# Sixteen steps dealt out anew, routing weights spread by DMA, and the readout put behind both scans

**Trace summary.** How to read it: one execution, slowest core, us unless ns; L and a number is a source line. 1 busy time by engine, 2 the same in 40 slices (tenths; PEclk the granted TensorE clock), 3 DMA queues, 4 the chain that set the end, 5 groups by cost and what they waited for, 6 DMA issues and landing times.

```text
span 1613.9 us, 31443 instructions
## 1 busy us (share of the span) xinstructions
PE 1361.8 (84%) x11380; PEld 1188.0 (74%) x11380; DVE 1289.8 (80%) x2871; ACT 941.3 (58%) x2014; POOL 1267.1 (79%) x638
## 2 busy tenths in 40 slices
PE   2345859898998989898998999898898989999997
PEld 1334848778787877878787787878787787878885
DVE  3867888889888888888888898988888888889530
ACT  2666556574757566574756657575756657474212
POOL 3998878897988887998888899788888799786011
PEclk9955979999999999999999999999999999999998
DMA  4231312131130213113130313113021311210101
GB/s 156 89 144 41 131 42 106 41 119 67 40 146 28 119 41 146 41 72 114 41 145 2 145 41 119 67 40 146 33 114 41 145 41 75 98 40 2 40 1 39
DMA packets 40794, 125.02 MB, mean 77 GB/s; under 512 B 6145, under 2 KB 23746, under 8 KB 32194
## 3 DMA queue, kind: packets, MB, share of 16 engines
q1 hardware_dynamic: 40642, 123.03, 20.2%
HBM read 80.03 MB, written 8.91 MB: 55 GB/s over the span
## 4 chain that ended last, share of the span: by engine, by line
PE 56%; DVE 18%; ACT 12%; issue 8%; POOL 4%; DMA 1%; SPq 0%; DVEq 0%; ACTq 0%; POOLq 0%
PE mb L1114 25%; PE mb L1146 12%; DVE h L875 8%; PE hT L1102 8%; ACT ytmp L601 4%; DVE acc L919 3%; PE mb L1123 3%; PE mb L1218 2%; POOL v L482 2%; POOL yside L494 2%; ACT mixT L616 2%; ACT abar L587 2%; PE mb L1252 1%; PE mb L1244 1%; PE mb L1156 1%
## 5 line engine op out<-in xcount | busy, mean ns | idle before, releaser
L875 DVE TENSOR_TENSOR_SCAN h<-abar,v 128x512 f32<-128x512 f32 x512 | 620.1, 1215 | 10.3 <-POOL v L482 10.3
L587 ACT ACTIVATE abar<-dt,negA 128x512 f32<-128x512 f32 x480 | 333.8, 696 | 400.6 <-DVE h L875 400.4
L1114 PE MATMUL mb<-whi,xhi 128*128 128x192 f16 x2048 | 517.4, 253 | 20.2 <-ACT acc L643 15.3
L494 POOL TENSOR_TENSOR yside<-yside,ytmp 128x768 f32<-128x768 f32 x224 | 410.4, 1832 | 155.7 <-ACT ytmp L601 155.3
L482 POOL TENSOR_TENSOR v<-u,bb 128x1024 f32<-128x1024 f32 x224 | 531.0, 2375 | 0.0
L1114 PE MATMUL mb<-wlo,xhi 128*128 128x192 f16 x2048 | 516.5, 252 | 0.0
L1114 PE MATMUL mb<-whi,xlo 128*128 128x192 f16 x2048 | 516.0, 252 | 0.0
L1102 PE MATMUL hT<-ident,h 128*128 128x128 f32 x2048 | 296.9, 291 | 148.4 <-ACT ytmp L601 97.1
L919 DVE SCALAR_TENSOR_TENSOR acc<-mb,rws,acc 128x192 f32<-128x192 f32 x896 | 315.5, 412 | 125.6 <-PE mb L1114 116.5
L1102 PEld LDWEIGHTS hT<-ident,h 128*128 128x128 f32 x2048 | 246.4, 150 | 187.2 <-DVE h L875 150.9
L601 ACT ACTIVATE ytmp<-hT,ccur 128x256 f32<-128x256 f32 x624 | 248.9, 465 | 49.5 <-PE hT L1102 27.8
(11 more groups left out here) (134 smaller groups left out, 1410.4 us busy)
## 6 DMA issues: line engine op xcount, KB each, us to landing
bb<-b_rows SPq DMA_DIRECT2D x64, 1024.0 KB, 6.0
xt<-x_dram SPq DMA_DIRECT2D x16, 512.0 KB, 5.2
dt<-dt_next SPq DMA_DIRECT2D x16, 512.0 KB, 2.9
u<-u_next SPq DMA_DIRECT2D x16, 512.0 KB, 4.1
late<-x2a SPq DMA_DIRECT2D x16, 512.0 KB, 2.9
late<-late SPq DMA_DIRECT2D x16, 512.0 KB, 4.1
out_dram<-outt SPq DMA_DIRECT2D x16, 512.0 KB, 3.0
late<-Wqkv_dram SPq DMA_DIRECT2D x1, 3072.0 KB, 11.2
```

Source lines behind the costliest of these rows:

```text
L494: g.tensor_tensor(yside[:], y_next[:, 1:4, :] if n == 0 else yside[:], ytmp[:, n % 2], ALU.add).then_inc(added_c, 1)
L587: a.activation(abar[half][:], src[:, half, :], ACT.Exp, scale=negA[:, half, n:n + 1]).then_inc(abar_done, 1)
L875: w.tensor_tensor_scan(h[:, n % 2, half, :], abar[half][:], v[:, n % 4, half, :], 0.0, ALU.mult, ALU.add).then_inc(scan_done, 1)
L1114: ins = m.matmul(dst, s[:, c, t * P:(t + 1) * P], wt[:, c, e * QKV:(e + 1) * QKV], start=j == 0, stop=j == len(parts) - 1)
```

**Timings so far.**

| what | value |
|---|---|
| time, median of 3 runs (lowest, highest) | 1615.97 us (1611.72, 1617.48) |
| profiled execution: its time, its span | 1615.82 us, 1613.9 us |
| TensorE matmul, busy | 1361.8 us, 84% |
| VectorE, busy | 1289.8 us, 80% |
| GpSimd, busy | 1267.1 us, 79% |
| ScalarE, busy | 941.3 us, 58% |
| moved by DMA | 125.02 MB, 77 GB/s |

**Reference program.**

```python
def scan_layer(x):                      # on layernorm(x), added to x
    xp = einsum('bld,kd->blk', x, W_x)  # 64 low-rank + 16 B + 16 C
    dt = softplus(einsum('blr,dr->bld', xp[..., :64], W_dt) + b_dt)
    A = -exp(A_log)
    # for each token:
    h = exp(dt[:, :, None] * A) * h + dt[:, :, None] * B[:, None, :] * x[:, :, None]
    y = einsum('bdn,bn->bd', h, C)
    return y + x * D_param

def attention_layer(x):                 # on layernorm(x), added to x
    logits = normalize(x) @ normalize(sim) - sigmoid(gates)
    # positive logits count; if a token has none, its two largest do
    rw = softmax(where(mask > 0, relu(logits), -inf))          # [b, t, 16]
    q, k, v = (einsum('bte,bted->btd', rw, einsum('btc,ecd->bted', x, W))
               for W in (q_proj, k_proj, v_proj))              # head of 64
    attn = softmax(causal(q @ k.T / 8)) @ v
    mixed = attn[:, :, None, :] * rw[..., None]                # [b, t, 16, 64]
    return einsum('bted,edc->btc', mixed, o_proj)
```

**Change tried.** The steps of the experts, the gating, the late experts' combines and the output tiles are dealt out anew; `xhi` and `xlo` become double buffers. The statistics of x are taken in step 13 of an earlier iteration, and x is loaded earlier. VectorE makes both scans of a state and then reads out the state before. The attention product is now formed transposed, with v laid twice side by side, so its result stands as channels by tokens (two copies of 64 rows). The routing weights, divided by the softmax sum, are turned by TensorE, stored to DRAM as 16 rows and spread by four DMAs of 64 partitions each; GpSimd multiplies the two straight into `mixT`. The eight transposes of each token tile and their copies are gone. The scores carry the factor and the sign in q, so that one reduction by minimum gives the bias of the exponential. Increments of a semaphore that nobody waits for (`stand`) are gone.

```diff
-EXPERTS_AT = {7: [0, 1], 8: [2], 9: [3], 10: [4], 11: [5, 6], 12: [7], 13: [8, 9], 14: [10, 11], 15: [12, 13]}
-LATE_AT = {0: [14], 3: [15]}
+EXPERTS_AT = {6: [0], 7: [1], 8: [2], 9: [3], 10: [4], 11: [5], 12: [6, 7], 13: [8], 14: [9, 10], 15: [11, 12]}
+LATE_AT = {0: [13], 2: [14], 3: [15]}
+LATE_COMBINE_AT = {1: [13], 2: [14], 3: [15]}
...
-TURN_AT = {0: 0, 1: 1, 3: 2, 5: 3}
-OUT_AT = {1: 0, 2: 1, 4: 2, 6: 3}
+MIX_AT = {2: 2, 3: 3}
+OUT_AT = {0: 0, 1: 1, 4: 2, 5: 3}
...
         # VectorE, step n
                     if "scan" in on:
                         scan(i, n, 0)
+                    if "scan" in on:
+                        scan(i, n, 1)
                     if reads:
                         readout(j, m, 0)
-                    if "scan" in on:
-                        scan(i, n, 1)
                     if reads and m not in OFF:
                         readout(j, m, 1)
...
-                    for e in LATE_AT.get(n, []) if "attend" in on else []:
-                        combine(i, e)
+                    for e in LATE_COMBINE_AT.get(n, []) if "attend" in on else []:
+                        combine(i, e)
...
+                    if n == 13 and -1 <= i < NB - 2:
+                        input_stats(i + 2)
...
         # GpSimd, mix_heads
-                g.tensor_tensor(mix[:, t % 2], at[:, t, :].unsqueeze(1).broadcast_to([P, NE, HD]),
-                                rwn[:, t, :].unsqueeze(2).broadcast_to([P, NE, HD]),
-                                ALU.mult).then_inc(mixed, 1)
+                if t % 2 == 0:
+                    pool.wait_ge(rw_spread[t // 2], (b + 1) * 32)
+                g.tensor_tensor(mixT[:, t % 2], atT[:, t * P:(t + 1) * P].unsqueeze(1).broadcast_to([P, KO, P]),
+                                spread_rw[:, t // 2, :, t % 2 * P:(t % 2 + 1) * P], ALU.mult).then_inc(mixed, 1)
...
         # DMA queue
+                if "attend" in on:
+                    wait_read(e, i, "rw")
...
+                    e.dma_start(rw_rows, rwT[:]).then_inc(rw_stored, 16)
+                    wait(e, rw_stored, (i - 1) * 16)
+                    for k in range(2):
+                        wait_filled(e, i, "pv" if k else "pt23")
+                        for odd in range(2):
+                            rows = rw_rows.rearrange("(j h) t -> h j t", h=2)[odd][:, k * 2 * P:(k + 1) * 2 * P]
+                            e.dma_start(spread_rw[odd * HD:(odd + 1) * HD, k],
+                                        rows.partition_broadcast(HD)).then_inc(rw_spread[k], 16)
...
         # TensorE
-            def turn_mix(i, t):
-                pe.wait_ge(mixed, (i - 3) * T + t + 1)
-                for k in range(2):
...
-                        ins = m.transpose(shared(what)[:, c * P:(c + 1) * P],
-                                          mix[:, t % 2, e:e + 2, :].rearrange("p e d -> p (e d)"), ident[:])
...
+                            turn(i, "rw", [rwn[:, t, :] for t in range(T)])
...
-                            for t in range(T):
-                                for j in range(t + 1):
-                                    ins = m.matmul(shared("pv")[:, t * HD:(t + 1) * HD], pt[:, j, t * P:(t + 1) * P],
-                                                   qkv[:, j, 2 * HD:3 * HD], start=j == 0, stop=j == t)
+                            for j in range(T):
+                                ins = m.matmul(shared("pv")[:, j * P:L],
+                                               vv[:, j].rearrange("p h d -> p (h d)"), pt[:, j, j * P:L], start=j == 0, stop=j == T - 1)
```

More of the change, by code:

```diff
@@ L66, in steps_of @@
             uses += [(f"e{e}.{k}", "attend", n) for k in range(2)]
-        uses += {3: [("xh.0", "project", n), ("xh.1", "project", n)], 5: [("logit", "project", 7)]}.get(n, [])
+        uses += {2: [("xh.0", "project", n), ("xh.1", "project", n)], 4: [("logit", "project", 6)]}.get(n, [])
         uses += {5: [("q", "attend", n), ("k", "attend", n)], 6: [("s0", "attend", n), ("s1", "attend", n)],
-                 8: [("s2", "attend", n), ("s3", "attend", n)], 11: [("pt1", "attend", n), ("pt0", "attend", n)],
+                 8: [("s2", "attend", n), ("s3", "attend", n)],
+                 11: [("rw", "attend", n), ("pt1", "attend", n), ("pt0", "attend", n)],
                  12: [("pt23", "attend", n)], 13: [("pv", "attend", n)]}.get(n, [])
-        if n in TURN_AT:
-            uses += [(f"mix{TURN_AT[n]}.{k}", "output", n) for k in range(2)]
         if n in OUT_AT:
@@ L130 @@
 ACT_SPLIT = ["hi0", "hi1", "hi2", "hi3"]
-VEC_STAT = ["stats", "aggr", "eps", "quot", "recip", "half", "corr", "rsq"]
+VEC_STAT = ["aggr", "eps", "quot", "recip", "half", "corr", "rsq"]
 ACT_STAT = ["ln", "y0"]
@@ L225, in scan_attention_kernel @@
         x2a = sb("x2a", [P, T, D])
[L226 to L227 removed]
+        xhi = sb("xhi", [P, 2, CH, L], F16)
+        xlo = sb("xlo", [P, 2, CH, L], F16)
         top8 = sb("top8", [P, T, 8])
@@ L241, in scan_attention_kernel @@
         x2c = late[:, 2 * T * L + T * D:].rearrange("p (t c) -> p t c", t=T)
-        mix = late[:, 0:2 * NE * HD].rearrange("p (k e d) -> p k e d", k=2, e=NE)
+        spread_rw = late[:, 0:2 * T * L].rearrange("p (k j c) -> p k j c", k=2, j=KO)
+        rw_rows = nc.dram_tensor("rw_rows", (NE, L), F32, kind="Internal").ap()
         wraw = late[:, 0:CH * NE * QKV].rearrange("p (h c) -> p h c", h=CH)
@@ L253, in scan_attention_kernel @@
         rwn = sb("rwn", [P, T, NE])
-        at = sb("at", [P, T, HD])
+        rwT = sb("rwT", [NE, L])
+        atT = sb("atT", [P, L])
+        vv = sb("vv", [P, T, 2, HD])
         mixT = sb("mixT", [P, 2, KO, P])
@@ L287, in scan_attention_kernel @@
         rw_kept, rwn_done = sem("rw_kept"), sem("rwn_done")
+        rw_stored, rw_spread = sem("rw_stored"), [sem(f"rw_spread{k}") for k in range(2)]
+        v_twice = sem("v_twice")
         mixed = sem("mixed")
-        passed = sem("passed")
         mb_full = [sem(f"mb{k}_full") for k in range(BANKS)]
@@ L403, in one @@
                     spread(-1, 1)
[L404 to L408, removed]
                 if isinstance(i, int) and i == 0:
@@ L442, in one @@
                     wait_read(e, i, "dtl")
-                    stand(e)
                     for g in range(NS // BG):
                         wait(e, b_spread[g], (i + 1) * 16)
-                        stand(e)
                     e.dma_start(b_rows, dtl[RANK:RANK + NS, :]).then_inc(b_kept, 16)
                     wait(e, b_kept, (i + 2) * 16)
-                    for g in range(NS // BG if not isinstance(i, int) or i >= 0 else 1):
-                        spread(i, g)
+                    spread(i, 0)
+                    if i + 2 < NB:
+                        e.wait_ge(pool_prep, step(POOL_PREP, "yinit", i + 1))
+                        load_x(i + 2)
+                    for g in range(1, NS // BG - 1 if i >= 0 else 1):
+                        spread(i, g)
+                if "attend" in on:
+                    wait_read(e, i, "rw")
+                    for k in range(2):
+                        wait(e, rw_spread[k], (i - 2) * 32)
+                    e.dma_start(rw_rows, rwT[:]).then_inc(rw_stored, 16)
+                    wait(e, rw_stored, (i - 1) * 16)
+                    for k in range(2):
+                        wait_filled(e, i, "pv" if k else "pt23")
[3 more added lines that the diff above has]
+                                        rows.partition_broadcast(HD)).then_inc(rw_spread[k], 16)
+                if "prepare" in on and (not isinstance(i, int) or i >= 0):
+                    spread(i, NS // BG - 1)
             iterations(e, one)
@@ L467, in _ @@
                             pattern=[[-1, P]], channel_multiplier=1).then_inc(pool_const, 1)
-            g.affine_select(out=causal[:], in_=causal[:], compare_op=ALU.is_ge, fill=MASKED, base=0,
+            g.affine_select(out=causal[:], in_=causal[:], compare_op=ALU.is_ge, fill=-MASKED, base=0,
                             pattern=[[-1, P]], channel_multiplier=1).then_inc(pool_const, 1)
@@ L519, in one @@
                             add_c(i, n - 2)
-                    if "output" in on and n in (1, 2):
-                        mix_heads(i, i - 3, n + 1)
+                    if "output" in on and n in MIX_AT:
+                        mix_heads(i, i - 3, MIX_AT[n])
                     if isinstance(i, int) and i == -1 and n == 12:
@@ L537, in one @@
                             g.tensor_tensor(y_next[:], y_next[:], xt[:], ALU.add).then_inc(pool_prep, 1)
-                        if n == 13:
+                        if n == 12:
                             dt_ready(pool, i + 1)
                             if "scan" in on:
-                                stand(pool)
                                 wait(pool, u_moved, (i + 1) * 16)
@@ L550, in one @@
                             b_times_u(i + 1, n - 14, u_next)
+                    if "attend" in on and n == 10:
+                        wait(pool, vec_att, step(VEC_ATT, "rinv", i - 2))
```

(83 more changed lines are left out.)

45 lines of the change are left out of this document (16 added, 29 removed).

**After the run.** Run time went up by 2.4%.

The changed kernel takes 1653.64 us (median of four runs, 1653.53 to 1654.91) beside 1615.41 us for the kernel before, a ratio of 1.0241 with a 95% interval of 1.0221 to 1.0261: 38 us slower, where some 75 us faster were forecast.

What follows compares the result with a forecast made beforehand. No engine alone was taken to set the time; a batch was TensorE's queue plus a few stops, with GpSimd bounding any gain at about 13%. 1616 - 50 (TensorE) - 25 (VectorE) gave about 1540 us, range 1490 to 1590.

Steps and rivals of the forecast that it cites:

- TensorE's queue plus a few stops: Steady batches: TensorE's queue, busy 91 of 100 us, plus a few stops, most around the change of batch, make a batch.
- 50 us off the queue: TensorE: 512 transposes of mixed heads go, 56 to 75 us; four narrow ones per batch return, some 7 us; net about 50.
- the 56% share of the chain: TensorE's part of the chain that ended last in the kernel before, beside VectorE's 18% and ScalarE's 12%.
- VectorE's row at the change of batch: Statistics of x (1.31 us) and combine (1.30 us) move out: up to 2.6 us on 15 boundaries, 39 us, 25 counted.
- Reading out behind both scans: VectorE's readouts: ScalarE gets its second decay sooner, but its last scaled tile is held back one scan; counted as zero.
- The strongest way to the other side: Readouts later by 1.2 us lengthen the 97 us wait, some 0.5 us in most of 256 steps; slower: 0.10.
- GpSimd's work would stay: Steady stretch: GpSimd's work is unchanged, and its 87 of 100 us busy bound any gain at about 13%.
- the expected gain: Whole kernel: 50 us from TensorE's queue and 25 us from VectorE's row, 1616 to about 1540 us; faster 0.84.

**Why the prediction was wrong.**

The main cause, outright: two output projections per batch stopped in front of PSUM banks that VectorE had not yet read. The four banks are shared by most matmuls, and a projection may not overwrite one before its last reader is done. The new deal put one such reader, the combine of expert 13, into step 1 and left the other, the third tile's residual, in step 5, while the second and the fourth projection moved up from steps 2 and 6 to steps 1 and 5. TensorE idled 92 us in all at these two places, ran the projections behind them at a lower clock (453 ns for a mean matmul, 384 ns with the banks freed), and held back the state's transposes that stood next in its queue. Putting those two VectorE reads one step earlier, with everything else of the change kept, took the kernel from 1653.6 to 1604.1 us: 49.5 us, more than the whole loss of 38 us. The first read alone gave 31.7 us, the second alone 7.5 us; together they gave 10 us more than the sum of the two.

Point by point:

- **A batch was taken to be TensorE's queue plus a few stops, so that 50 us off the queue would be 50 us off the time.** This is the step that failed. It counted the work in the queue and took the stops as given, while the change dealt out anew exactly what decides them: in which step a bank is claimed and in which step its last reader comes. The freed work is real. Over ten steady batches TensorE was busy 830.9 of 920 us before and 812.5 of 956 us after, so 83.1 and 81.2 us a batch; but its idle time rose from 8.9 to 14.4 us a batch. With the two banks freed earlier it was busy 805.7 of 920 us, 80.6 us a batch, 2.5 us or 40 us over 16 batches below the kernel before, and yet the batch took 92.04 us beside 92.17. TensorE was not the bound that the 56% share of the chain suggested: its work could be taken out and the batch stayed, because its stops grew by as much, from 8.9 to 11.4 us. The granted clock did not come back either: it was 0.94 in these batches, 0.95 in the changed kernel and 0.96 in the kernel before.
- **VectorE's row at the change of batch was to get up to 2.6 us shorter, of which 25 us in all were counted.** The row did get shorter: step 0, in which it lies, fell from 9.26 to 6.71 us, by 2.55 us, the full size. But half of it is the combine, and moving that out of step 0 is what kept the second projection waiting for its bank: putting it back made step 0 1.1 us longer and the kernel 31.7 us faster. A read that looked movable was holding a buffer.
- **Reading out behind both scans was counted as zero.** Right as far as it was run: with the readout alone put back between the scans the changed kernel took 1656.8 us (1651.4 to 1663.8) beside 1653.6 us. With the banks freed it was not tried.
- **The strongest way to the other side: later readouts lengthen the transposes' wait for ScalarE's tiles, and GpSimd stops for the new transfers, ending near 1650 us.** The time came true by luck, the mechanism did not. That wait fell from 97.1 to 63.2 us in the changed kernel, and with the banks freed it was 94.9 us, no longer than before. GpSimd waited 28.5 us for the transfers, in two instances, so not once a batch, and all scans together waited 9.0 us for its products, 10.3 us before. That GpSimd's work would stay was not right either: its product for the mixed heads took 29 us more in all.
- **What the expected gain became.** With the banks freed, 12 us against the kernel before were left (9.3 us between the profiled executions), and they came from outside the steady batches: the last scan starts 4 us earlier, most of it in the second batch, and the end is 5 us shorter. Another part went into a turning moved up too early: TensorE waited in step 2 for ScalarE's normalized input, with a state's transposes behind it. Expert 0 moved back to step 7 on top of the freed banks changed nothing (1603.4 us); with the input turned in step 3 as well the kernel took 1584.7 us, 18.7 us less and 1.9% faster than the kernel before. The remaining 45 us to the forecast are not explained by a run. The steps 7 to 10 still take 22.2 us there, 19.9 before: TensorE stops some 2 us in front of the turning of state 6, until ScalarE has scaled the tiles of state 5, and the experts come late behind it. In the kernel before, the fourth projection stood in that place in the queue, 3.67 us of work in a steady batch, and the turning behind it waited 0.18 us. Whether it should go back there was not tried.

**What to carry to other kernels.**

When work moves between steps, write down for every shared buffer who reads it last and in which step, and whether the next claimant's step comes before: an engine that works in program order stops at the claim, and everything behind it stops too, however ready it is. Work taken from the busiest engine is gained only if its stops do not grow by as much; compare busy and idle time a batch, not the share in the chain. A read that comes a step late may cost more than its own time: a combine that takes 1.3 us cost about 2 us a batch by standing a step late, 31.7 us in all.

**What the runs showed of the hardware.**

GpSimd's product for the mixed heads took 2.36 us each after the change and 1.91 us before, for the same 128x1024 f32 result, 64 times, so 29 us more in all. Before, both inputs were small tiles repeated by the access pattern (64 and 16 values per token); after, one input is a full 128x1024 tile. The other elementwise operations of GpSimd with at least one full tile of that size took 2.35 to 2.38 us in both kernels. No run changed the input's form alone, so that this is the reason is not shown. It cost little here: the output projections waited for it once, 7.8 us.

The transfers that spread B, 1 MB each, took longer to land, 8.1 us in the median against 6.0 us, with 159.03 MB moved in place of 125.02 MB; GpSimd's products, which read them, waited 1.6 us in all for any transfer.
